# A four-layer graph network on one core: the zeroing of the count matrix split over four engines, edge tests moved into the build loop, postponed transposes, preloaded gather indices, and GpSimd's power in the last groups

### What does this kernel compute?

```python
def segment_mean(h):                       # as layers 0, 1 and 2 use it
    s = segment_sum(h[src], dst, num_segments=n)
    return s / maximum(segment_sum(ones, dst), 1.0)[:, None]

h = maximum(layernorm(x), 0); x = x + L0(h)   # two SAGE convolutions, rows scaled to unit length
h = maximum(layernorm(x), 0); x = x + L1(h)   # log map, one convolution, exp map
h = maximum(layernorm(x), 0); x = x + L2(h)   # three SAGE convolutions
h = maximum(layernorm(x), 0); x = x + L3(h)   # attention over the edges, 8 heads:
#   score = exp(clip(sum(K[src] * Q[dst]) / sqrt(16), -5, 5))
#   attn  = segment_sum(V[src] * score) / (segment_sum(score) + 0.001)
#   h = layer_norm(x + attn, gamma1, beta1)
#   h = h + relu(layer_norm(h, gamma2, beta2) @ Wo + bo)
```

### Which lines change?

The count matrix is zeroed in four shares: VectorE, GpSimd and ScalarE each write one, and a transfer copies a fourth from VectorE's zeros. The tests on the edges after the first three move from VectorE to GpSimd, one operation after each group of the build loop, and the flag that comes of them is gathered in turn 12 and read in turn 20 of the loop; the registers for the windows are loaded in two portions per turn. Pass 0 loads its first tiles of x before the weights and works out the statistics of a tile before the scale of the tile ahead of it. At the head of passes 1, 2 and 3 the transposes of the first two or three tiles go into the fifth tile's products (LATE_TURNS) and pass 1 postpones each transpose by three tiles. The attention's first 20 index columns are loaded during the build. In the last two groups GpSimd works out the inverse root by a power, ScalarE's Ln and Exp and VectorE's refinement fall away, and the last group's steps are put earlier.

```diff
-LAG = {0: (0, 1, 0, 2), 1: (0, 1, 0, 1), 2: (1, 2, 3, 3), 3: (1, 2, 0, 2), 4: (0, 0, 0, 1), 5: (0, 0, 0, 1), 6: (0, 1, 0, 1)}
+LAG = {0: (0, 1, 0, 2), 1: (0, 1, 0, 3), 2: (1, 2, 3, 3), 3: (1, 2, 0, 2), 4: (0, 0, 0, 1), 5: (0, 0, 0, 1), 6: (0, 1, 0, 1)}
 SCALED = (2, 3)
-FILL = {1: (20, 4, 8), 2: (16, 4, 14), 3: (12, 4, 16), 4: (10, 4, 8), 5: (10, 4, 8)}
-TURNED = {0: 2, 1: 1, 2: 3, 3: 2, 4: 1, 5: 1, 6: 2}
+FILL = {1: (4, 5, 10), 2: (16, 4, 14), 3: (12, 4, 16), 4: (10, 4, 8), 5: (10, 4, 8)}
+TURNED = {0: 2, 1: 3, 2: 3, 3: 2, 4: 1, 5: 1, 6: 2}
 TURN_AT = {1: (17, 24), 2: (20, 24), 3: (17, 24), 4: (17, 24), 5: (17, 24), 6: (6, 13)}
+LATE_TURNS = {1: ((14, 18), (22, 24)), 2: ((24, 24), (24, 24)), 3: ((24, 24), (24, 24), (24, 24))}
...
+        words, ends = counts[:, :].bitcast(F32), (0, 3584, 6144, 22272, (NT * NA + D) // 2)
+        zeros_dve, zeros_copied, zeros_act, zeros_pool = (words[:, a:b] for a, b in zip(ends, ends[1:]))
+        is_edge, col_over, pair_over = dst_cols[:, :].bitcast(F32), test[:, 1, :], pair_rel
...
+            sp.wait_ge(first_zeroed, 1)
+            sp.dma_start(zeros_copied, zeros_dve[:, 0:ends[2] - ends[1]]).then_inc(zero_copied, 16)
...
+            sp.dma_start(v.first_index[:, :], t["src_cols"][:, 0:(GS - 1) * GC]).then_inc(first_in, 16)
...
+            nc.gpsimd.memset(zeros_pool, 0.0).then_inc(column_sums, 2)
...
+            def mark_edges():
+                chain.step(nc.gpsimd.tensor_scalar(is_edge, dst_cols[:, :], float(PAD_DST), None, ALU.is_lt))
+
+            def nodes_over():
+                chain.step(nc.gpsimd.tensor_scalar(col_over, col_rel[:, :], float(P), None, ALU.is_ge))
+
+            def pairs_over():
+                chain.step(nc.gpsimd.tensor_scalar(pair_over[:, :], pair_rel[:, :], float(WP), None, ALU.is_ge))
+
+            def either_over():
+                chain.step(nc.gpsimd.tensor_tensor(col_over, col_over, pair_over[:, :], ALU.add))
+
+            def edges_over():
+                chain.step(nc.gpsimd.tensor_tensor(col_over, col_over, is_edge, ALU.mult))
+
+            def any_fails():
+                pool.wait_ge(flat_tested, 1)
+                nc.gpsimd.tensor_tensor(test[:, 0, :], test[:, 0, :], col_over, ALU.add).then_inc(all_tested, 1)
...
+            for g, between in enumerate((make_ident, make_lanes, mark_edges, nodes_over, pairs_over, either_over, edges_over, any_fails)):
+                differences(Num(2 + g))
+                between()
+            with pool.Fori(0, TB - 5) as k:
...
             chain = Chain(dve, dve_steps)
-            half = (NT * NA + D) // 2
-            chain.step(nc.vector.memset(counts[:, half:2 * half].bitcast(F32), 0.0))
+            nc.vector.memset(zeros_dve, 0.0).then_inc(first_zeroed, 1)
...
-            chain.step(nc.vector.tensor_tensor(more, far, here, ALU.is_equal))
-            chain.step(nc.vector.scalar_tensor_tensor(more, here, float(PAD_DST), more, ALU.is_lt, ALU.mult))
-            chain.step(nc.vector.tensor_tensor(fails, fails, more, ALU.max))
-            chain.step(nc.vector.tensor_scalar(more, col_rel[:, :], float(P), None, ALU.is_ge))
-            chain.step(nc.vector.scalar_tensor_tensor(more, dst_cols[:, :], float(PAD_DST), more, ALU.is_lt, ALU.mult))
-            chain.step(nc.vector.tensor_tensor(fails, fails, more, ALU.max))
-            chain.step(nc.vector.tensor_scalar(more, pair_rel[:, :], float(WP), None, ALU.is_ge))
-            chain.step(nc.vector.scalar_tensor_tensor(more, dst_cols[:, :], float(PAD_DST), more, ALU.is_lt, ALU.mult))
-            chain.step(nc.vector.tensor_tensor(fails, fails, more, ALU.max))
-            chain.step(nc.vector.tensor_reduce(worst[:, 0:1], fails, AX.X, ALU.max))
-            chain.step(nc.vector.tensor_copy(worst[:, 1:2], worst[:, 0:1]))
-            nc.vector.tensor_copy(worst[:, 2:4], worst[:, 0:2]).then_inc(worst_ready, 1)
-            dve.wait_ge(flag_done, 1)
-            chain.step(nc.vector.tensor_copy(worst_row[:, :], flag_bank[0:1, 0:P]))
-            chain.step(nc.vector.tensor_reduce(worst[0:1, 0:1], worst_row[:, :], AX.X, ALU.max))
-            chain.step(nc.vector.tensor_tensor(v.odd[:, :], worst[0:1, 0:1], gap_flag[:, 0:1], ALU.max))
+            chain.step(nc.vector.scalar_tensor_tensor(more, far, float(PAD_DST - 1), here, ALU.min, ALU.is_equal))
+            nc.vector.tensor_tensor(fails, fails, more, ALU.max).then_inc(flat_tested, 1)
+            dve.wait_ge(flat_tested, 1)
+
+            def gather_fails():
+                dve.wait_ge(all_tested, 1)
+                chain.step(nc.vector.tensor_reduce(worst[:, 0:1], fails, AX.X, ALU.max))
+                chain.step(nc.vector.tensor_copy(worst[:, 1:2], worst[:, 0:1]))
+                nc.vector.tensor_copy(worst[:, 2:4], worst[:, 0:2]).then_inc(worst_ready, 1)
+
+            def set_flag():
+                dve.wait_ge(flag_done, 1)
+                nc.vector.tensor_copy(worst_row[:, :], flag_row[0:1, :]).then_inc(flag_read, 1)
+                dve.wait_ge(flag_read, 1)
+                chain.step(nc.vector.tensor_reduce(worst[0:1, 0:1], worst_row[:, :], AX.X, ALU.max))
+                chain.step(nc.vector.scalar_tensor_tensor(v.odd[:, :], worst[0:1, 0:1], 1.0, gap_flag[:, 0:1], ALU.min, ALU.max))
...
+            def turn(k, last=False, flag=False):
                 for j in range(UB // GB):
+                    if flag and j == 1:
+                        set_flag()
                     if not (last and j == UB // GB - 1):
                         sides(Num(j + 1, k, UB // GB))
-                    if j == 0:
-                        pair_starts = starts[0:1, 0:2 * STREAM].rearrange("a (h m two) -> a h m two", h=2, two=2)
-                        _, first = nc.values_load_multi_w_load_instructions(
-                            pair_starts[:, :, bass.ds(k * (UB // 2), UB // 2), 0], engines=(ENG.DVE,), min_val=0, max_val=NA - WP,
-                            skip_runtime_bounds_check_because="bounded above by the min, below by the node numbers")
+                    pair_starts = starts[0:1, 0:2 * STREAM].rearrange("a (h m two) -> a h m two", h=2, two=2)
+                    _, first = nc.values_load_multi_w_load_instructions(
+                        pair_starts[:, :, bass.ds(k * (UB // 2) + j * (GB // 2), GB // 2), 0], engines=(ENG.DVE,), min_val=0,
+                        max_val=NA - WP, skip_runtime_bounds_check_because="bounded above by the min, below by the node numbers")
                     for i in range(GB):
                         q = Num(GB * j + i, k, UB)
                         (q + 1).count(dve, mm_done)
                         (q + 1).count(dve, column_sums)
-                        window = cols[:, :, bass.ds(first[i % 2 * (UB // 2) + 2 * j + i // 2], WP)]
+                        window = cols[:, :, bass.ds(first[i % 2 * (GB // 2) + i // 2], WP)]
...
+            dve.wait_ge(first_zeroed, 1)
+            dve.wait_ge(act_zeroed, 1)
+            dve.wait_ge(zero_copied, 16)
+            with dve.Fori(0, MID_TURN) as k:
+                turn(k)
+            gather_fails()
+            with dve.Fori(MID_TURN, FLAG_TURN) as k:
+                turn(k)
+            turn(FLAG_TURN, flag=True)
+            with dve.Fori(FLAG_TURN + 1, TB - 1) as k:
...
+            nc.scalar.activation(zeros_act, zero[:, :].to_broadcast([P, ends[3] - ends[2]]), ACT.Copy).then_inc(act_zeroed, 1)
...
+                load(0, Num(0))
+                load(0, Num(1))
                 load_weights(0)
+                load(0, Num(2))
...
+                    first = dt.k is None and dt.c == 0
+                    if not (p == 0 and dt.k is None and dt.c < 2):
+                        load_next(p, dt)
+                    if p and first:
+                        sp.wait_ge(d_done, NT * p)
+                        sp.wait_ge(s_ready, NT * p)
+                        if p < 6:
+                            load_weights(p + 1)
...
                 if begun and p == 1:
-                    stage(lambda d: transpose(p, d), dt, TURNED[p])
-                    stage(lambda d: products(p, d), dt, TURNED[p])
                     return
+                late = LATE_TURNS.get(p, ()) if dt.k is None and dt.c <= AHEAD else ()
...
+                    if late:
+                        for d, (turn, multiply) in enumerate(late):
+                            if dt.c == AHEAD and source == turn:
+                                transpose(p, Num(d))
+                            if dt.c == AHEAD and source == multiply:
+                                products(p, Num(d))
+                        continue
...
+                    if p == 0:
+                        stage(lambda d: new_x(p, d), dt, x)
                     if norm > x:
                         stage(lambda d: norm_bias(p, d), dt, norm)
                     if x:
                         stage(lambda d: new_x(p, d), dt, x)
                     stage(lambda d: new_out(p, d), dt, 0)
                     stage(lambda d: log_argument(p, d), dt, norm)
```

(104 more changed lines are left out.)

38 lines of the change are left out of this document (22 added, 16 removed).

### What did one profiled run look like?

How to read it: one execution, slowest core, us unless ns; L and a number is a source line. 1 busy time by engine, 2 the same in 40 slices (tenths; PEclk the granted TensorE clock), 3 DMA queues, 4 the chain that set the end, 5 groups by cost and what they waited for, 6 DMA issues and landing times. The chain is left out here.

```text
span 2307.2 us, 45110 instructions
## 1 busy us (share of the span) xinstructions
PE 1653.2 (72%) x10229; PEld 1150.1 (50%) x10229; DVE 1372.3 (59%) x3608; ACT 936.1 (41%) x2333; POOL 1191.8 (52%) x1458
## 2 busy tenths in 40 slices
PE   1666665799898999999994666566566665666664
PEld 0222222355454656565664556556555555555553
DVE  8888887633565653333564555565555556555554
ACT  2777775533464432222221333333333333333333
POOL 4444443522453430000115777777777777777772
PEclk9555555899998999999996877777877778777675
DMA  2000000200111110111235444444444444444441
GB/s 76 0 0 0 0 0 15 62 22 27 44 54 47 57 49 28 30 30 30 84 102 170 125 138 137 124 137 140 138 139 138 136 125 138 140 138 139 138 126 48
DMA packets 148866, 188.65 MB, mean 82 GB/s; under 512 B 25795, under 2 KB 117316, under 8 KB 148804
## 3 DMA queue, kind: packets, MB, share of 16 engines
q0 software_dynamic: 38784, 105.96, 16.1%
q1 hardware_dynamic: 110020, 82.00, 11.2%
HBM read 162.82 MB, written 25.04 MB: 81 GB/s over the span
## 5 line engine op out<-in xcount | busy, mean ns | idle before, releaser
L1330 POOL DMA_INDIRECT counts<-keys_values,a_index x808 | 797.7, 987 | 250.0 <-issue 180.1
L812 PE MATMUL z_bank<-y_parts,counts 128*128 128x384 bf16 (+1 forms) x3658 | 649.9, 329 | 4.8 <-DMA y_parts<-in_L_gnn_bq 4.0
L1419 PE MATMUL acc_bank<-counts 128*128 128x136 f32 x1616 | 336.8, 370 | 384.4 <-DVE counts L1533 351.1
L1419 PEld LDWEIGHTS acc_bank<-counts 128*128 128x128 f32 x1616 | 283.2, 255 | 425.4 <-DVE counts L1533 387.6
L812 PEld LDWEIGHTS z_bank<-y_parts,counts 128*128 (+1 forms) x3658 | 361.2, 99 | 234.5 <-issue 15.5
L1525 DVE TENSOR_TENSOR counts<-aq_bank,counts 128x512 f32<-128x512 f32 x202 | 139.6, 691 | 404.6 <-DMA counts<-keys_values,a_index 375.0
L1361 ACT ACTIVATE counts<-a_clipped 128x32 f32<-128x32 f32 x202 | 46.3, 229 | 663.2 <-DVE a_clipped L1538 663.2
L381 POOL TENSOR_TENSOR key_low_build<-iota_b_build,src_cols_build 128x768 bf16<-128x768 bf16 x102 | 151.9, 1489 | 210.3 <-DVE flat_build L452 196.1
L1400 PE MATMUL aq_bank<-counts 128*128 128x128 bf16 x2424 | 244.9, 274 | 17.4 <-DMA a_beta<-in_L_gnn_beta 14.3
L1400 PEld LDWEIGHTS aq_bank<-counts 128*128 128x128 bf16 x2424 | 221.5, 129 | 32.0 <-issue 17.7
L1033 DVE TENSOR_REDUCE z_sum<-z_bank 128x128 f32<-128x384 f32 x150 | 83.6, 557 | 192.4 <-PE z_bank L812 191.4
(11 more groups left out here) (162 smaller groups left out, 2140.4 us busy)
## 6 DMA issues: line engine op xcount, KB each, us to landing
counts<-group_rel_rows SPq DMA_DIRECT2D x34, 768.0 KB
counts<-keys_values,a_index POOLq DMA_INDIRECT x808
self_term<-s_out SPq DMA_DIRECT2D x150, 64.0 KB, 1.6
s_in<-self_term SPq DMA_DIRECT2D x150, 64.0 KB, 1.8
residual<-x_in SPq DMA_DIRECT2D x75, 64.0 KB, 1.6
counts<-query_parts SPq DMA_DIRECT2D x34, 96.0 KB, 2.1
x_in<-in_x SPq DMA_DIRECT2D x50, 64.0 KB, 1.8
x_in<-residual SPq DMA_DIRECT2D x50, 64.0 KB, 1.9
```

The source lines that it names most:

```text
L812: return nc.tensor.matmul(bank(p, dt)[:, 0:width], counts[:, bass.ds(dt.value(P) + source * NA, P)], y3[(p - 1) % 2][:, source, 0:width], ...
L1330: nc.gpsimd.indirect_dma_start(rows_kv[:, j, c, :], None, v.kv, bass.IndirectOffsetOnAxis(index[:, j, c:c + 1], 0)).then_inc(gathered[j], 16)
L1419: ins = nc.tensor.matmul(acc_bank[ga.slot()][:, 0:TW], pick[:, s2.slot(3), c, :], msg[:, s2.slot(3), c, :], start=j == 2 and c == 0, stop= ...
```

### What were the times without the change?

| | |
|---|---|
| median of 3 runs | 2308.3 us (2305.07 to 2311.78) |
| profiled execution, its own time | 2309.34 us |
| profiled execution, span | 2307.2 us |
| busy: TensorE / VectorE / ScalarE / GpSimd | 72% / 59% / 41% / 52% |
| mean granted TensorE clock | 0.791 of full speed |

### Did it help?

The kernel now needs 3.2% less time.

The changed kernel takes 2234.26 us (median of 4 runs, 2233.19 to 2241.47) against 2309.45 us before: 0.9683 of the time, 95% interval 0.9658 to 0.9709, 75 us less. The profiled execution has a span of 2231.1 us, 76.1 us less than the profiled one before.

What follows compares the result with a forecast made beforehand. Four stretches, each bound by one engine's order, were to gain 15 (build) + 4 (input pass) + 16 (heads of passes) + 4 + 9 (attention) = 48 us, taken as 43 for overlaps: 2265 us, 8 in 10 between 2249 and 2284.

Steps and rivals of the forecast that it cites:

- The build loop: Build loop: flag work inside a saturated loop and GpSimd's inserted tests give back about 5 us.
- strongest way to be slower: Build loop: registers loaded twice per turn cost saturated VectorE 1 us in each of 51 turns, ending at 2316 us; slower 0.04.
- The head of the build: Ahead of the build loop: smaller zeroing share brings keys about 11 us earlier, fewer tests remain; near 20 us gained.
- Pass 0: Input pass: x before the weights and the new order give 4 us; nearly full TensorE limits more.
- Pass 1: Head of pass 1: with the first transposes postponed, TensorE's stream runs on; 10 us gained.
- Passes 2 and 3: Heads of passes 2 and 3: fifth tile's products go ahead of the waiting transpose; 4 us and perhaps 2 us.
- The attention: Attention: earlier first gather 4 us; at the end four roots 6 us and the last group's overlap 3 us.
- the terms outside the loop: Gains forecast for head of build 20, pass 0 4, pass 1 10, passes 2 and 3 6, attention 13 us.
- the range: Whole kernel: 8 times in 10 between 2249 and 2284 us, around a forecast of 2265 us.

### Why was the prediction wrong?

The kernel became 75 us faster (2309.45 to 2234.26 us), where 43 us were forecast. The main cause of the miss, and the largest single gain, is the way in which VectorE loads the window registers in the build loop. Before, eight registers were loaded at the head of each of 51 turns. Such a load stands in VectorE's own order ahead of the additions and takes 1.855 us, and the one-hot operation beside it hides about 1 us of that; the rest, 0.82 us, was idle time in each turn, 42.1 us in all. The change loads four registers ahead of each of the two groups of additions, and each load of 0.979 us hides behind an operation of 1.5 us: 6.7 us of idle time were left. Put alone into the kernel before, this edit took 39 us off (2306.98 to 2267.84 us); taken out of the changed kernel, it cost 29.7 us (2263.91 us). With the eight loaded twice the kernel before took 91 us longer.

Point by point:

- **The build loop, forecast 5 us slower, measured 26.9 us faster: the step that failed.** The forecast called VectorE saturated in the loop, gave the register loads no term in its sum, and named the second load per turn as its strongest way to be slower, 1 us in each turn. The sign was wrong: the split loads were worth 39 us alone. VectorE was busy for 300.87 of the loop's 343.1 us. The page before did show 42.1 us of idle time ahead of the window additions, but with TensorE as the releaser of 39.9 us of it, and the forecast left it out. When the load was doubled and the idle time rose to 137.7 us, the page still named TensorE for 137.6 us. The tests and the flag in the loop do cost something, and more than forecast: 12 us where 5 us were forecast (316.2 against 304.5 us for a loop with the split loads alone).
- **The head of the build, forecast 20 us, measured 14.2 us.** The forecast took VectorE's own zeroing for what held the edge keys and expected them 11 us earlier; they came 5.1 us earlier. That zeroing shrank from 16.42 to 3.04 us as forecast, but VectorE's next scalar operation was blocked for 11.80 us until GpSimd's zeroing had ended, at 17.39 us. GpSimd had zeroed half of the matrix before, too, until 20.33 us, and its share had hardly shrunk (16.46 to 14.26 us). With GpSimd's share cut from 16992 to 7456 words, VectorE's raised and the transfers reordered, the same operation took 0.17 us and the loop began at 24.6 in place of 31.3 us. The forecast asked whether the input transfers keep up and did not ask what GpSimd's zeroing holds up.
- **Pass 0, forecast 4 us, measured 4.0 us.** The first transpose came 9.6 us after the start of the build's last products; with the old order put back it came after 13.4 us and the kernel took 3.2 us more, which is within the noise. So the size fits, and that the new order is its cause is not settled.
- **Pass 1, forecast 10 us, measured 14.2 us.** The forecast saw the stall at the head alone. Postponing each transpose by three tiles also ended a wait of 0.23 to 0.39 us in every later tile: 5.20 us per tile became 4.67, and TensorE's idle time in the pass fell from 15.7 to 4.3 us. With the old pass 1 the changed kernel took 16.5 us more.
- **Passes 2 and 3, forecast 6 us, measured 0.7 us for all of passes 2 to 6.** The forecast let the fifth tile's products fill TensorE's wait of 8.28 us for a transpose's input. The wait did not go away, it became four waits of 7.74 us in all; without this part the kernel took 2234.32 us, the same time. What it would be worth to have that input sooner, no run shows.
- **The attention, forecast 13 us, measured 16.0 us.** The first gather's wait fell by 3.6 us; how much of it reached the end is not settled, for with the first index columns copied by ScalarE again the kernel took 1.9 us more, which is within the noise. The stretch from the last gathered product to the last sum fell from 26.5 to 16.7 us; with the roots back on ScalarE alone it was 23.9 us and the kernel took 7.2 us more. GpSimd's two operations took 0.79 us per root where 1.1 us were forecast, and they spare ScalarE's load of a table, 1.28 us, that made up most of VectorE's wait.

The direction was right, and the terms outside the loop came to 53 us against 49.1 measured (14.2 + 4.0 + 14.2 + 0.7 + 16.0). That they come so near is partly luck: errors of -5.8 us at the head of the build and -5.3 us in passes 2 to 6 stand against +4.2 us in pass 1 and +3.0 us in the attention. The loop alone carried the time out of the range.

### What carries over to other kernels?

Register loads on a compute engine are not busy time on the page, and the wait behind them can be put down to another: with the loads doubled, 137.6 of 137.7 us went to TensorE, with two loads of four in their place 52.5 of 55.2 us to no one ("issue"). Where an engine idles again and again behind a named releaser that was already done, look at the engine's own queue, and put loads in small portions behind long operations. Before work goes from one engine to another, ask what the two share: VectorE was spared 13.4 us of zeroing here and then stood blocked for 11.8 us by GpSimd's. And look whether an edit removes a wait or moves it: four waits of 7.74 us in place of one of 8.28 us gained nothing, while a wait of 4.35 us for weights that only a later product needs gave 6.6 us when it was put off.

### What did the runs show of the hardware?

- A load of window registers from on-chip memory into VectorE took 0.979 us for four and 1.855 us for eight registers, so 0.219 us per further register ((1.855 - 0.979) / 4). The Trainium skill (Runtime: NRT & Kernel Launch, section "Instruction fetch mechanics") speaks of some 200 ns per register for the launch code's loads from HBM; the figure here, from on-chip memory, is close to it.
- A scalar operation of VectorE on 128x7 numbers took 11.80 us beside a GpSimd zeroing of 14.26 us and ended with it, while VectorE's own zeroing of 3.04 us ran beside GpSimd's unhindered. The Trainium skill (SBUF — State Buffer, section "Who interferes with whom") says that an operation of VectorE in a mode that takes two ports, which `tensor_scalar` can enter, and a GpSimd instruction exclude each other for the whole instruction of the one that came first; the trace agrees for one GpSimd instruction. In which mode the operation ran, no run shows. With eight GpSimd instructions in a row, 14.50 us in all, VectorE did not get in between two of them (12.04 us).
- The granted clock rose at different moments in executions with the same work in pass 0. Through the build loop it was 0.54 in both, near its lower level of 0.50 (1.2 GHz), with TensorE busy for 234 of 316 us. From 358 to 376 us it was 0.81 in the changed kernel, for most of that time at the higher level (2.4 GHz), and still 0.50 in the one with GpSimd's zeroing cut into eight. At the higher level tiles followed each other in 1.83 us and the weight product took 0.70 us; at the lower one it was 3.09 and 1.22 us. From the loop's start to the first sum of pass 1 the two took 374.9 and 379.1 us. At the head of pass 1 the clock was 0.75 from 405 to 420 us in the changed kernel and 1.00 in the one with the index columns copied by ScalarE again, and the pass took 107.9 and 104.6 us from its first sum to its last. So a difference of 4 us around passes 0 and 1 between two profiles says nothing by itself.
